# Order of VectorE's three operations in a scan step, and the tick of one expert output, in a two-layer MetaFormer kernel

## The chip, the cores and the metric

One core of a Trainium2 chip. The metric is the device time of one execution in microseconds, median of several runs. The kernel drives all engines itself: TensorE (PE, with its weight loads PEld), VectorE (DVE), ScalarE (ACT), GpSimd (POOL) and SyncE (SP, which issues the DMAs).

## What is computed

An input of 32 images of 56 x 56 x 64 passes two layers. Layer 0 adds a 3x3 convolution of the normalized input, then a mixture of 8 experts (hidden width 128, top 2 by a softmax router) on normalized tokens. Layer 1 adds a Mamba block along H (each of the W columns of an image is a sequence of 56), then a second mixture of 8 experts (hidden width 64, top 2). The core of the Mamba block, cut:

```python
x  = x + conv(ln(x));  t = t + moe0(ln(t))
xc, z = split(x_in @ W_in.T); xc = silu(conv1d(xc))
dt, B, C = softplus(...), ..., ...           # from xc
def step(h, inp):                            # D_INNER 128 channels, D_STATE 16 states
    dA_t, dBu_t, C_t = inp                   # dA = exp(dt*A), dBu = dt*xc*B
    h = dA_t * h + dBu_t
    y = einsum('bds,bs->bd', h, C_t)
    return h, y
x = x + rms(((y + xc * D_skip) * silu(z)) @ W_out.T);  t = t + moe1(ln(t))
```

## The kernel before, in words

Three images are in work at a time, as stages of one loop body: stage F (layer 0) of image i + 1, stage M (the Mamba block) of image i, stage B (rms, second mixture, store) of image i - 1. `ticks()` writes out by hand 128 ticks; each tick is a list of jobs, and every engine runs its own part of every job in that order, so each engine is one in-order queue, and semaphores tie the queues together. The loop over images repeats the list (`iterations`); only the first and last images are written out apart.

A tick is one scan step: the columns of an image are cut into 8 chunks (448 wide for chunks 0, 1, 4, 5, 336 for the others), each chunk has 16 states, and tick t = 16 k + s is state s of chunk k. For one step:

- TensorE's `broadcast` (L1344) puts row s of B into one of three PSUM banks `pB[t % 3]`. It is issued two ticks ahead, at the end of the tick (`spread`), and waits for the product of the bank's last user, step t - 3 (`g_done`).
- VectorE's `core` (L1134 to L1147): the product of the step before (`product(a, t - 1)`, L1131: the states times the row of C, from PSUM and `rows_b` to `state`), the B product of this step (L1143: `dtx` times the broadcast row, in the PSUM bank), and the scan (L1146, in the same bank). The scan waits for ScalarE's decay (L889) and for its B product, the product for its scan, for the row of C that a DMA brings (`rows_in`), and for a free `state` buffer out of four. At state 0 the B product also waits for `dtx` from GpSimd.
- GpSimd's `accumulate` (L688) adds the product of step t - 1 to `ysum`, in tick t.

Beside the steps, the ticks hold, on VectorE: the second half of the conv stack's copies in ticks 10 and 12 (L1000); reductions of the layer norms (ln1 L960, L963; ln4 L968, L970) in ticks 0, 6, 15, 21, 25, 29, 100, 104; the adds after the convolution (`conv_t`, L1022) in 16, 18 and 24; the gates of the Mamba block (`pre_gate` L1098, L1101 in ticks 6, 22, 38, ...; `pre_split` L1110 two ticks on; `pre_parts` L1117 two more; `post_gate` L1156, L1159 in ticks 2, 18, 34, ...; `post_sum` L983); the routers (`route`, L1040 to L1083, in ticks 27 to 31 for the second layer and 35 to 39 for the first); and the adds of the expert outputs (`y_t`, L1092). A job named early in a tick stands ahead of the step, a late one behind it.

The experts: for a pair of group j and expert e, TensorE makes the hidden layer (`expert_in`, L1280), ScalarE the GELU (L815), GpSimd multiplies by the routing weights that SP's DMAs spread over partitions (`expert_weigh`, L696), TensorE adds up the output in `pY` (`expert_out`, L1293, L1297). After a group's last expert ScalarE copies it out (`y_copy`, L826), TensorE transposes it (`y_t`, L1307) and VectorE adds it to the tokens (L1092). f0 to f3 are the four groups of the first layer, b0 to b3 those of the second, f12 is expert 2 of group 1. `y_t` falls on ticks 43 (b0), 57 (f0), 73 (f1), 89 (f2), 99 (f3), 107, 115 and 123 (b1 to b3); its tick comes from the half tick of the last `expert_out`, and where it would fall on ticks 4 to 8 of a chunk it is put on tick 9 of it. The transposes of `y_t` take one of two PSUM banks `pM`, given out in turn to all such jobs (`SHARED`).

GpSimd also runs the big element-wise operations of the norms (L626, L632, L638, L641: 112 x 1792) and the softplus factors (L656, each behind a factor from ScalarE, L874).

Of the kernel before, what the change touches and what calls it, by code (L numbers as in the profile page):

```python
# [35 lines left out]
NG = len(GROUPS)  # L36
# [26 lines left out]
def ticks():  # L63
# [7 lines left out]
    def put_half(half, *job):  # L71
        (late if half % 2 else early)[half // 2].append(job)
# [83 lines left out]
    for tick, tag, n in WINDOWS:  # L156
        todo, pairs[tag] = pairs[tag][:n], pairs[tag][n:]
        span = 2 * (3 if tick % S == 0 else 5)
        for u, (st, *pair) in enumerate(todo):
            put_half(2 * tick + span * u // n, st, "expert_in", *pair)  # L160
        ahead = 0 if tag in started else 5
        started.add(tag)
        for u, (st, *pair) in enumerate(todo):
            half = max(2 * tick - 2 + ahead, free[-MSLOTS] if len(free) >= MSLOTS else 0)
            if tuple(pair[:2]) not in groups:
                groups.add(tuple(pair[:2]))
                put_half(half, st, "bias_in", *pair[:2])
            put_half(half, st, "mask_in", *pair)
            for wh in range(WH):
                half = 2 * tick + 3 + ahead + (S - ahead) * (WH * u + wh) // (WH * n)  # L170
                put_half(half + 1, st, "expert_weigh", *pair, wh)
            free.append(half + 2)
            half += 2
            put_half(half + 2, st, "expert_out", *pair)
            if pair[-1] == last[tag]:
                put_half(half + 3, st, "y_copy", *pair[:2])
                tick_ = half // 2 + 2
                put_half(2 * (S * (tick_ // S) + 9) if 4 <= tick_ % S <= 8 else 2 * tick_, st, "y_t", *pair[:2])
    assert not pairs["b"] and not pairs["f"]

# [6 lines left out]


TICKS = ticks()

SHARED = {"pre_in": ("xc", "z"), "pre_proj": ("bc", "dt"), "post_out": ("",), "cstack": ("",),
# [75 lines left out]
def build(nc, x, conv_w, conv_b, gate_w, gate_b, W1, b1, W2, b2, W_in, dconv_w, dconv_b, W_xproj, W_dt, b_dt,  # L267
          A_log, D_skip, W_out, ln_w, router_w, w1, bb1, w2, bb2, out):
    with ExitStack() as ctx:
# [137 lines left out]
        def upto(name, value):  # L407


            if isinstance(value, int) and value <= 0:  # L410
                return sems["loaded"], loads[0]
            return sems[name], value

        def nth(name, image, n=1):

            return upto(name, image * per[name] + n)
# [19 lines left out]
        def cols(k):  # L436

            wh, j0, n = CHUNKS[k]
            return wh, j0, n, n * TILE
# [476 lines left out]
        def _(dve):  # L916
# [203 lines left out]
            def product(a, t):  # L1120

                k = t // S
                n, old = cols(k)[-1], t - NST
                if old >= 0:
                    dve.wait_ge(*nth("acc_done", a, old // S * (S - 1) + max(old % S, 1)))
                else:
                    dve.wait_ge(*nth("acc_done", a, old % S - (S - 1)))
                dve.wait_ge(*nth("scan_done", a, t + 1))
                dve.wait_ge(*nth(f"rows_loaded{t // GS % CSLOTS}", a, 16 * (t // (GS * CSLOTS) + 1)))
                r = (CPARTS * (t % GS + 1) - 1) * n  # L1130
                dve.tensor_tensor(state[:, t % NST, :n], pB[t % BBANKS][:, :n], rows_b[:, t // GS % CSLOTS, r:r + n],  # L1131
                                  ALU.mult).then_inc(sems["g_done"], 1)

            def core(body, a, k, s):  # L1134
                n, t = cols(k)[-1], S * k + s
                h = pB[t % BBANKS][:, :n]

                if t:
                    product(a, t - 1)
                if s == 0:  # L1140
                    dve.wait_ge(*nth("dtx_done", a, k + 1))
                dve.wait_ge(*nth("B_ready", a, t + 1))
                dve.tensor_tensor(h, dtx[:, k % 2, :n], h, ALU.mult).then_inc(sems["dBu_done"], 1)  # L1143
                dve.wait_ge(*nth("decay_done", a, t + 1))
                dve.wait_ge(*nth("dBu_done", a, t + 1))
                dve.tensor_tensor_scan(out=h, data0=dA[:, s, :n], data1=h, initial=0.0, op0=ALU.mult,  # L1146
                                       op1=ALU.add).then_inc(sems["scan_done"], 1)  # L1147
# [4 lines left out]
            def post_gate(body, a, k):  # L1152
# [8 lines left out]
            parts = dict(ln1=ln1, ln4=ln4, rms1=rms1, post_sum=post_sum, cstack=cstack, mstack=mstack, conv_t=conv_t, route=route,  # L1161
                         y_t=y_t, pre_gate=pre_gate, pre_split=pre_split,
                         pre_parts=pre_parts, core=core, core_tail=core_tail, post_gate=post_gate)
            iterations(dve, lambda body: run_jobs(body, parts))

# [239 lines left out]
```

## Time and profile before

| | us |
|---|---|
| median of 3 runs | 14584.36 (14581.27 to 14587.92) |
| the profiled execution | 14578.06 |
| its span on the core | 14576.1 |
| mean granted TensorE clock | 0.696 |

The median says what the kernel costs; all other numbers come from the one profiled execution, which is 6 us below it. In a timeline each line is a start (us from the span's start), a duration, the engine, the line of the kernel, the operation and what it writes and reads; in brackets is how long the engine sat idle before it, and what ended that.

### The profile page before, as it was taken

The numbers are of one execution on the slowest core, as the hardware profiler recorded it, in microseconds if no ns is written. First come the engines' busy times: TensorE is split into PE (matmuls) and PEld (weight loads), VectorE is DVE, ScalarE is ACT, GpSimd is POOL, SyncE is SP. The second block draws the span as 40 slices with busy tenths as digits, with TensorE's granted clock in tenths as the row PEclk, the third lists the DMA queues.
The fourth block names the chain that finished last, engine by engine and source line by source line (L and its number), as shares of the span: only waits on it lengthen the run. The fifth ranks groups of instructions, "written<-read, shape, count | busy, mean of one in ns | idle before, by whom it ended". The sixth has DMA issues, their size and how long they took to land.

```text
span 14576.1 us, 164632 instructions
## 1 busy us (share of the span) xinstructions
PE 8576.6 (59%) x29383; PEld 3324.5 (23%) x29383; DVE 11267.6 (77%) x16877; ACT 8148.3 (56%) x15252; POOL 9716.7 (67%) x8859
## 2 busy tenths in 40 slices
PE   4566555665555655566555656555565555655555
PEld 2222222222222222222222222222222222222221
DVE  3877777777787777877777777778777787777886
ACT  3555555555555555555555555555555555655564
POOL 4666667666666666677666766666666667666675
PEclk7666667676766777667666766766676677766766
DMA  3444444544445443444444454444544444443443
GB/s 72 107 119 106 102 104 113 118 109 103 107 103 123 112 107 101 106 120 113 108 104 101 117 120 105 106 106 106 122 109 106 102 107 121 110 108 103 103 122 92
DMA packets 993603, 1575.67 MB, mean 108 GB/s; under 512 B 320400, under 2 KB 723008, under 8 KB 992320
## 3 DMA queue, kind: packets, MB, share of 16 engines
q1 hardware_dynamic: 992320, 1562.62, 43.8%
q14 instruction: 973, 7.97, 0.2%
q8 instruction: 310, 5.08, 0.1%
HBM read 1498.01 MB, written 64.23 MB: 107 GB/s over the span
## 4 chain that ended last, share of the span: by engine, by line
DVE 29%; issue 22%; PE 20%; POOL 10%; ACT 10%; DMA 4%; SPq 2%; DVEq 1%; POOLq 1%; ACTq 0%
DVE pB L1146 8%; PE pH L1280 6%; DVE pB L1143 6%; POOL hid L696 4%; DVE state L1131 4%; PE pY L1297 3%; POOL ysum L688 3%; PE pM L1332 3%; ACT dA L889 2%; ACT hid L815 2%; DMA rows_b<-rows_d 2%; DMA xin<-in_x_dram 2%; POOL lo L656 1%; DVE ysum L1156 1%; PE pB L1344 1%
## 5 line engine op out<-in xcount | busy, mean ns | idle before, releaser
L688 POOL TENSOR_TENSOR ysum<-ysum,state 128x448 f32<-128x448 f32 (+1 forms) x3584 | 3651.3, 1019 | 3310.2 <-DVE state L1131 3301.2
L1146 DVE TENSOR_TENSOR_SCAN pB<-dA,pB 128x448 f32<-128x448 f32 (+1 forms) x4096 | 4009.7, 979 | 433.2 <-DVE pB L1143 14.6
L696 POOL TENSOR_TENSOR hid<-hid,mask 128x448 f32<-128x448 f32 (+1 forms) x3072 | 3123.4, 1025 | 86.7 <-DMA mask<-weights_f_d 39.7
L1344 PE MATMUL pB<-bc,pickm 128*128 128x448 bf16 (+1 forms) x4096 | 1674.7, 421 | 2273.4 <-DVE state L1131 2253.1
L1143 DVE TENSOR_TENSOR pB<-dtx,pB 128x448 f32<-128x448 f32 (+1 forms) x4096 | 2300.6, 562 | 629.7 <-PE pB L1344 478.1
L889 ACT ACTIVATE dA<-dt,A 128x440 f32<-128x440 f32 (+1 forms) x4096 | 2151.8, 603 | 1013.5 <-POOL dt L669 735.3
L1131 DVE TENSOR_TENSOR state<-pB,rows_b 128x448 f32<-128x448 f32 (+1 forms) x4096 | 2309.1, 564 | 473.0 <-DMA rows_b<-rows_d 241.8
L815 ACT ACTIVATE hid<-pH,hbias_f 128x336 f32<-128x336 f32 (+1 forms) x2048 | 1087.3, 582 | 1160.9 <-PE pH L1280 1153.5
L1297 PE MATMUL pY<-hid,wout_f 128*64 128x448 f32 (+1 forms) x4096 | 1189.0, 669 | 867.7 <-POOL hid L696 866.5
L1344 PEld LDWEIGHTS pB<-bc,pickm 128*128 128x128 bf16 x4096 | 428.8, 107 | 4619.5 <-DVE state L1131 3434.3
L1280 PE MATMUL pH<-dual_f,win_f 64*128 64x448 f32 (+1 forms) x4096 | 1245.8, 693 | 392.1 <-ACT hid L815 385.4
L656 POOL TENSOR_TENSOR lo<-lo,fac 128x448 f32<-128x448 f32 (+1 forms) x768 | 786.1, 1024 | 729.0 <-ACT fac L874 728.5
L815 ACT ACTIVATE hid<-pH,hbias_b 128x336 f32<-128x336 f32 (+1 forms) x1024 | 544.9, 583 | 735.5 <-PE pH L1280 732.2
L718 ACT ACT_TABLE_LOAD x719 | 922.5, 1283 | 12.7
L1280 PE MATMUL pH<-dual_b,win_b 64*128 64x336 f32 (+1 forms) x2048 | 722.1, 796 | 214.3 <-ACT hid L815 214.2
L1238 PE MATMUL pY<-cst,cw 128*64 128x336 f32 (+1 forms) x3072 | 688.6, 574 | 218.3 <-ACT square L789 116.0
L1092 DVE TENSOR_TENSOR x<-pM,x 112x512 f32<-112x512 f32 (+1 forms) x256 | 159.7, 624 | 811.1 <-PE pM L1307 811.0
L1297 PE MATMUL pY<-hid,wout_b 128*64 128x336 f32 (+1 forms) x2048 | 612.8, 688 | 113.6 <-POOL hid L696 113.6
L856 ACT ACTIVATE rest<-pM 32x448 f32<-32x448 f32 (+1 forms) x256 | 124.2, 485 | 962.0 <-PE pM L1332 962.0
L688 POOL TENSOR_TENSOR ysum<-state 128x448 f32<-128x448 f32 (+1 forms) x256 | 261.1, 1020 | 515.1 <-DVE state L1131 515.1
L1280 PEld LDWEIGHTS pH<-dual_f,win_f 64*128 64x128 f32 x4096 | 388.1, 232 | 947.7 <-ACT hid L815 711.6
L1332 PE MATMUL pM<-xc,wx 128*128 128x448 f32 (+1 forms) x512 | 404.9, 893 | 329.8 <-DVE xc L1098 329.4
(177 smaller groups left out, 14175.3 us busy)
## 6 DMA issues: line engine op xcount, KB each, us to landing
rows_b<-rows_d SPq DMA_DIRECT2D x1024, 448.0 KB, 5.0
rows_b<-rows_d SPq DMA_DIRECT2D x1024, 336.0 KB, 4.7
mask<-weights_f_d SPq DMA_DIRECT2D x1024, 224.0 KB, 4.6
mask<-weights_f_d SPq DMA_DIRECT2D x1024, 168.0 KB, 4.4
mask<-weights_b_d SPq DMA_DIRECT2D x512, 224.0 KB, 4.4
mask<-weights_b_d SPq DMA_DIRECT2D x512, 168.0 KB, 3.5
xin<-in_x_dram SPq DMA_DIRECT2D x128, 196.0 KB
residual_d<-x SPq DMA_DIRECT2D x32, 784.0 KB, 4.9
```

Of the source, the lines that this page charges most:

```text
L656: TT(lo[:, :n], lo[:, :n], by[:, :n], ALU.mult).then_inc(sems["dt_product"], 1)
L688: TT(ysum[:, k % 2, :n], before, state[:, t % NST, :n], ALU.add).then_inc(sems["acc_done"], 1)
L696: TT(hid[:, slot, :n], hid[:, slot, :n], mask[:, m, wh, :n], ALU.mult).then_inc(sems["weighed"], 1)
L718: act.preload_act_table_set(tables)
L815: go(hid[:, WH * slot + wh, :n], pH[wh][:, :n], ACT.Gelu, bias=hbias[t][:, e:e + 1]).then_inc(sems["gelu_done"], 1)
L889: go(seqs(dA[:, s, :], n)[:, :, 1:H], seqs(dt[:, :], n)[:, :, 1:H], ACT.Exp, scale=A[:, s:s + 1]).then_inc(sems["decay_done"], 1)
L1131: dve.tensor_tensor(state[:, t % NST, :n], pB[t % BBANKS][:, :n], rows_b[:, t // GS % CSLOTS, r:r + n], ALU.mult).then_inc(sems["g_done"], 1)
L1143: dve.tensor_tensor(h, dtx[:, k % 2, :n], h, ALU.mult).then_inc(sems["dBu_done"], 1)
L1146: dve.tensor_tensor_scan(out=h, data0=dA[:, s, :n], data1=h, initial=0.0, op0=ALU.mult, op1=ALU.add).then_inc(sems["scan_done"], 1)
L1280: i = mm(pH[wh][:, :m], win[t][rs, e * 128:(e + 1) * 128], dual[t][rs, c0:c0 + m], start=True, stop=True)
L1297: i = mm(pY[wh * C:wh * C + C, :m], wout[t][:, e, :], hid[:, slot + wh, :m], start=False, stop=False, skip_group_check=True)
L1344: mm(bank[:, :m], pickm[:, s:s + 1].broadcast_to([128, 128]), bc[:, k % 2, :m], start=True, stop=True).then_inc(sems["B_ready"], 1)
```

## The change

In VectorE's step the product of the step before goes from ahead of the B product to behind it: B product t, product t - 1, scan t. No operation is added or taken away, and no wait. In `ticks()`, the `y_t` of the first layer's groups, except the last, is put two ticks later before the rule of ticks 4 to 8 is applied.

```diff
             if pair[-1] == last[tag]:
                 put_half(half + 3, st, "y_copy", *pair[:2])
-                tick_ = half // 2 + 2
+                tick_ = half // 2 + (4 if tag == "f" and pair[1] < NG - 1 else 2)
                 put_half(2 * (S * (tick_ // S) + 9) if 4 <= tick_ % S <= 8 else 2 * tick_, st, "y_t", *pair[:2])
...
-                if t:
-                    product(a, t - 1)
                 if s == 0:
                     dve.wait_ge(*nth("dtx_done", a, k + 1))
                 dve.wait_ge(*nth("B_ready", a, t + 1))
                 dve.tensor_tensor(h, dtx[:, k % 2, :n], h, ALU.mult).then_inc(sems["dBu_done"], 1)
+                if t:
+                    product(a, t - 1)
                 dve.wait_ge(*nth("decay_done", a, t + 1))
                 dve.wait_ge(*nth("dBu_done", a, t + 1))
```

## Rows read from the trace of the kernel before

**Rows 1.** The page, first part: busy us, share of span, instructions.
```profile
PE 8576.6 (59%) x29383; PEld 3324.5 (23%) x29383; DVE 11267.6 (77%) x16877; ACT 8148.3 (56%) x15252; POOL 9716.7 (67%) x8859
```
**Rows 2.** Waits of VectorE: us in total, times, longest.
```profile
DVE x L1092 <- PE pM L1307: 811.0, 231, 32.8
DVE pB L1143 <- PE pB L1344: 478.1, 318, 3.2
```
**Rows 3.** Timeline of VectorE, undisturbed 448-wide steps.
```profile
7189.67 1.10 DVE L1146 TENSOR_TENSOR_SCAN pB<-dA,pB 128x448 f32<-128x448 f32 x1
7190.67 1.05 DVE L1156 SCALAR_TENSOR_TENSOR ysum<-xc,dskip,ysum 128x336 f32<-128x336 f32 x1
...
7195.26 0.62 DVE L1131 TENSOR_TENSOR state<-pB,rows_b 128x448 f32<-128x448 f32 x1
7195.80 0.62 DVE L1143 TENSOR_TENSOR pB<-dtx,pB 128x448 f32<-128x448 f32 x1
7196.52 1.10 DVE L1146 TENSOR_TENSOR_SCAN pB<-dA,pB 128x448 f32<-128x448 f32 x1
7197.71 0.62 DVE L1131 TENSOR_TENSOR state<-pB,rows_b 128x448 f32<-128x448 f32 x1
```
**Rows 4.** Timeline, a 336-wide scan and an independent operation behind it.
```profile
7144.88 0.86 DVE L1146 TENSOR_TENSOR_SCAN pB<-dA,pB 128x336 f32<-128x336 f32 x1
7145.64 0.66 DVE L1098 SCALAR_TENSOR_TENSOR xc<-pM,dcb,xc 128x448 f32<-128x448 f32 x1
```
**Rows 5.** Line L960 in 6900 to 8000 us: three images, first and last start.
```profile
L960 DVE TENSOR_REDUCE stat_c<-xin x3: 2019/2020/2020, 6935.2 to 7833.5; 112x28 f32<-112x1792 f32 x3
```
**Rows 6.** Timeline of GpSimd, ticks 8 to 10: first and last of four.
```profile
6964.10 1.13 POOL L688 TENSOR_TENSOR ysum<-ysum,state 128x448 f32<-128x448 f32 x1 [1.32 <-DVE state L1131]
...
6972.46 3.58 POOL L632 TENSOR_TENSOR xh_f<-xh_f,stat_c 112x1792 f32<-112x1792 f32 x1
```
**Rows 7.** Timeline, tick 24.
```profile
7023.77 0.51 DVE L1110 TENSOR_TENSOR rest<-pM,bc 64x336 f32<-64x336 f32 x1
7024.43 0.51 PE L1249 MATMUL pM<-ident,square 128*112 128x128 f32 x3 [2.14 <-DVE rest L1110]
```
**Rows 8.** Timeline of GpSimd, ticks 31 and 38; below, the chain of waits, tick 31.
```profile
7056.75 3.19 POOL L632 TENSOR_TENSOR xh_f<-xh_f,stat_t 112x1792 f32<-112x1792 f32 x1
7086.40 0.89 POOL L688 TENSOR_TENSOR ysum<-ysum,state 128x336 f32<-128x336 f32 x1 [3.13 <-DVE state L1131]
...
7057.15 3.05 DVE score L1069
```
**Rows 9.** Timeline of all engines, ticks 57 to 60.
```profile
7155.56 0.65 PE L1307 MATMUL pM<-ident,ychan 128*112 128x128 f32 x4 [3.53 <-ACT ychan L826]
7156.24 0.69 DVE L1092 TENSOR_TENSOR x<-pM,x 112x512 f32<-112x512 f32 x1 [4.96 <-PE pM L1307]
...
7157.74 1.16 ACT L815 ACTIVATE hid<-pH,hbias_f 128x448 f32<-128x448 f32 x2 [2.24 <-PE pH L1280]
...
7160.87 1.49 POOL L656 TENSOR_TENSOR lo<-lo,fac 128x448 f32<-128x448 f32 x1 [2.48 <-ACT fac L874]
...
7165.78 0.46 PE L1344 MATMUL pB<-bc,pickm 128*128 128x336 bf16 x1
```
**Rows 10.** Timeline, product 59 and its accumulation, from two answers.
```profile
7163.44 0.50 DVE L1131 TENSOR_TENSOR state<-pB,rows_b 128x336 f32<-128x336 f32 x1
...
7173.74 0.90 POOL L688 TENSOR_TENSOR ysum<-ysum,state 128x336 f32<-128x336 f32 x1
```
**Rows 11.** Timeline, product 66.
```profile
7192.81 0.62 DVE L1131 TENSOR_TENSOR state<-pB,rows_b 128x448 f32<-128x448 f32 x1 [0.55 <-DMA rows_b<-rows_d]
```
**Rows 12.** Timeline, tick 71: the projection and ScalarE behind it.
```profile
7203.23 0.99 PE L1332 MATMUL pM<-xc,wx 128*128 128x448 f32 x2 [2.03 <-DVE xc L1098]
...
7204.34 0.53 ACT L856 ACTIVATE rest<-pM 32x448 f32<-32x448 f32 x1 [0.94 <-PE pM L1332]
```
**Rows 13.** Timeline of TensorE, tick 103.
```profile
7304.98 1.46 PE L1332 MATMUL pM<-xc,wx 128*128 128x336 f32 x2 [1.36 <-DVE xc L1098]
```

## The prediction

> **What bounds the kernel now.** I read the page's busy times first. VectorE is busy for 77% of the span, GpSimd for 67%, and no engine is full [rows 1], so the end is set by stretches with different limits, and VectorE's share says little by itself. Next, VectorE's waits: the largest are for the transposes of the expert outputs at L1092 (811 us over 231 waits) and for the broadcast of B at L1143 (478 us over 318) [rows 2]. In these places something else is late, and a faster VectorE only waits longer. Then the timeline of VectorE where nothing interrupts it. A 448-wide step takes 2.45 us: product to B product 0.54, B product to scan 0.72, scan to product 1.19 [rows 3]. The two pairs in which the second operation reads what the first wrote have a hole: the scan starts 0.10 us after the listed end of its B product, the product 0.09 after its scan. An operation that needs nothing from its forerunner starts before the listed end: 0.54 after an operation of 0.62, and 1.00 after a scan of 1.10 [rows 3]. The 336-wide scan lets an independent follower start after 0.76 [rows 4]. One image of the loop takes (7833.5 - 6935.2) / 2 = 449 us [rows 5]. So I followed the chain of waits through one image (6935 to 7385 us) and ask, at each hand-over between engines, how the new order moves it.
>
> **The step.** B product, product of the step before and scan no longer have a dependent neighbour, so a 448-wide step should take 1.00 + 0.54 + 0.54 = 2.08 us: 0.37 saved, 0.18 of it ahead of the scan and 0.19 behind it. A step with another VectorE operation behind its scan has only the first hole to lose and saves 0.18. The pairs B product to product and product to scan stand nowhere in the trace. Their bounds are 0.54 (the nearest pair, product to B product: the same kind of operation, shape and mix of PSUM and SBUF) and 0.72 (behind a wait). I take 0.54; with 0.72 twice, the step takes 2.44 and nothing is saved.
>
> The rows therefore say that an independent operation need not wait for the one ahead to end. [...]
>
> Against this stands a price. After a scan the product used to start 1.19 later; now the next B product goes first, and it starts at 1.00 + 0.54 = 1.54. Where VectorE comes out of a wait or another operation and the old product is the first thing due, it starts 0.54 later (336 wide: about 0.42). GpSimd's accumulation and TensorE's broadcast two steps on wait for it. It is also queued now behind the B product's wait for the broadcast. SyncE's row loads wait for products five steps old and are not reached.
>
> **The sum over one image**, in the order of time; each stretch counts only if the chain of waits runs through VectorE there.
>
> Steps 7 to 10: GpSimd waits 1.32 us for product 7 and then runs accumulation, two rms operations and the normalization without a gap until 6976.0, which release the conv stack [rows 6]. Product 7 starts behind B product 7, product 6, scan 7 and B product 8: 2.62 instead of 2.45 us. Loss 0.2.
>
> Steps 11 to 24 are VectorE's on the chain from the conv stack's copies to L1110, whose end TensorE awaits, after 2.14 us of idle time, for the third conv transpose [rows 7]. Seven of the fourteen steps have nothing behind the scan (11, 13, 14, 17, 19, 20, 23): 7 x 0.37 + 7 x 0.18 = 3.85. TensorE is nearly full there with conv matmuls, but meets VectorE at the first transposes' adds and at the variance of step 21, so part of the gain moves it too. Bounds 2.1 (its idle time alone) and 3.7; I take 3.0.
>
> Steps 25 to 31: all have another operation behind the scan, six times 0.18 = 1.1. In step 31 VectorE's L1069, two SBUF inputs, takes 3.05 us against a GpSimd normalization of 3.19 that began 0.4 earlier [rows 8]: it ends when GpSimd does. GpSimd starts after product 30, which now comes 0.54 later, so about 0.3 goes back. Gain 0.8.
>
> These rows show one engine held for the other's whole operation. The Trainium skill, SBUF — State Buffer, section "Who interferes with whom", says the same of a VectorE operation with two SBUF inputs against a reading GpSimd operation, whichever issues first; by it L1069 could slip ahead where its start passes GpSimd's, and the 0.3 would not be lost.
>
> Steps 37 to 40, second routing: the same collision twice, GpSimd's work begins with the accumulation that waits 3.13 us for product 37 [rows 8]. Twice 0.42 later, two or three times 0.18 back: between -0.9 and +0.5, taken -0.5.
>
> Expert output f0. Of the first layer's four groups the formula moves only this one, from tick 57 to 59: group 1 lands on 73 and group 2 on 89 either way, by the rule that puts ticks 4 to 8 of a chunk on 9, and group 3 is excepted. The move takes four transposes and their weight loads and one VectorE add, and no DMA, past TensorE's expert inputs f12 and f13, post_out 2, expert output f10 and the broadcasts for 59 and 60. Now TensorE stands 3.53 us at the transposes for ScalarE's copy, VectorE 4.96 at the add, ScalarE 2.24 for f12's hidden matmuls and GpSimd 2.48 for ScalarE's factor [rows 9]. With the transposes away, f12 need not wait for the copy: ScalarE goes on straight after it, so up to 2.2 us earlier. But the transposes then stand between the broadcast for 60 and expert input f14, and cost 0.65 there [rows 9]. And VectorE's wait does not vanish: at tick 59 its add stands ahead of B product 59 and behind the same busy TensorE, whose broadcast for 60 is issued at 7165.78 [rows 9]; less 2.2 and plus 0.6 the add starts near 7164.2, 8 us later than before, and VectorE, there early, still waits some 5 us. Products 58 and 59 come late, which GpSimd's queue covers, as it is some 10 us behind the products there [rows 10]. Gain 2.2 - 0.65 = 1.5 at best, 0 at worst; taken 1.0.
>
> Steps 66 to 70: product 66 waits 0.55 us for the rows' DMA [rows 11]; B product 67 now fills that (0.72), and three steps save 0.37 each: 1.8. What follows, the projection, finds TensorE idle for 2.03 us but ScalarE for 0.94 only [rows 12]. Taken 0.8, between 0.5 and 1.8.
>
> Steps 99 to 102, from the add of f3 to the projection, for which TensorE idles 1.36 us [rows 13]: four times 0.18 and two times 0.19, 1.1.
>
> Step 106: GpSimd's chain starts from the first product behind an expert output: loss 0.4. At steps 72 and 88 the same delay falls on a GpSimd that next waits for ScalarE, and costs nothing; without that cover, 0.5 each.
>
> Sum: -0.2 + 3.0 + 0.8 - 0.5 + 1.0 + 0.8 + 1.1 - 0.4 = 5.6 us per image, 179 us over 32 images. The profiled execution is 14578.06 us with a span of 14576.1, 6 us below the median of 14584.36: 14578 - 179 = 14399, and with the two single savings of 0.37 behind ScalarE's decays (steps 54 and 118) left out above, rounded, **14,390 us**. Low ends: -0.2 + 2.1 + 0.5 - 0.9 + 0 + 0.5 + 0.7 - 0.4 = 2.3, or 14,504. High ends: -0.2 + 3.7 + 1.1 + 0.5 + 1.5 + 1.8 + 1.1 + 0.4 = 9.9, or 14,261.
>
> **Rivals.** *Gains cut short.* The conv stretch is TensorE's and f0's wait only moves: those terms fall to 1 and 0, the sum to about 2.6 - 0.5, and the time is 14,510. For it: VectorE's long waits [rows 2] show how often another engine is last. Chance 0.14.
>
> *The hold stays.* Pairs take 0.72 even without a dependence, and only the prices remain: 0.2 to 0.5 at five hand-overs, about 2 us, against 1.0 from f0: 32 us slower, 14,610. Against it: every independent pair of rows 3 and 4. [...] Chance 0.05.
>
> *Slower through the broadcast.* Place: ticks 47 to 66, 81 and 97, where VectorE waits at L1143, 478.1 / 32 = 15 us an image [rows 2]. The product now waits along, and with it GpSimd's accumulation, which blocks the expert weighing behind it; that feeds TensorE, which is late already. It decides where GpSimd's backlog is shorter than that wait plus 0.54. If half of the 15 us comes through, 7.5 + about 3 for products late behind expert outputs, less 5 us of gains, is 5.5 us an image: 14,750. Against it: in that stretch GpSimd takes up product 59, written at 7163.44, only at 7173.74 [rows 10]. Chance 0.06.
>
> *All of it counts*: 128 x 0.18 + some 85 x 0.19 = 39 us an image, 13,330. That needs VectorE to be last everywhere, which rows 2 deny. Chance 0.01.
>
> **Chances.** Forecast with its own range 14,260 to 14,500: 0.74. About 0.2% (29 us) is what a measurement of this kernel tells from no change. Faster: 0.74, 0.01 and 0.10 of the first rival, whose 0.04 and 0.02 of the second fall within 0.2%: 0.85 and 0.06. Slower: the other 0.03 of the second and the third, 0.09. The range for 8 in 10 runs from the high ends to past the first rival's time, 14,250 to 14,540.
>
> **What would show it.** Right: steps of about 2.08 us (1.60 for 336), no idle time ahead of scans, TensorE's wait at L1249 for L1110 much shorter, VectorE's total wait at L1092 and L1143 larger, not smaller, the add of f0 still waiting. Wrong: steps still at 2.45; longer GpSimd waits for products in ticks 47 to 98; an image over 449 us.

## The result and the profile after

The changed kernel takes 14052.79 us (median of 4 runs, 14042.26 to 14067.7) against 14582.82 for the kernel before on the same chip: ratio 0.9635, 95% interval 0.962 to 0.965. It is 3.65% faster; the forecast was 14,390 us, 1.3%, and the low end of its range 14,250. The direction was right, the size too small by a factor of 2.8. The profiled execution of the changed kernel took 14061.96 us, 9 us over its median. Gains below are told per image, the share of the time saved times 14,576 us over 32 images: 16.6 us for the change, where the sum had 5.6.

The page of the changed kernel, first part (busy us, share of span, instructions); compare [rows 1]:

```profile
PE 8316.3 (59%) x29383; PEld 3253.3 (23%) x29383; DVE 10775.9 (77%) x16877; ACT 8130.9 (58%) x15252; POOL 9737.1 (69%) x8859
```

VectorE lost 492 us of busy time; TensorE lost 260 us with the same 29383 matmuls, which the forecast did not have. Waits of VectorE after (us in total, times, longest); L1141 is now the line of the B product:

```profile
DVE pB L1141 <- PE pB L1344: 953.0, 529, 3.6
DVE x L1092 <- PE pM L1307: 828.1, 226, 37.1
...
DVE stat_c L960 <- DMA xin<-in_x_dram: 152.1, 31, 6.4
```

and the last of them before:

```profile
DVE stat_c L960 <- DMA xin<-in_x_dram: 55.7, 31, 4.1
```

The wait for the broadcast doubled (478.1 in [rows 2]): a faster VectorE waits longer there, as foreseen. At the adds of the expert outputs it does not: 811.0 us became 828.1, 0.5 an image, while the image became 16.6 us shorter, so TensorE came to most of these transposes earlier too. The wait for the next image's input grew by 3.0 us an image. Timeline of VectorE after, bare 448-wide steps (B product, product, scan, next B product), then two successive 336-wide scans:

```profile
6950.75 0.60 DVE L1141 TENSOR_TENSOR pB<-dtx,pB 128x448 f32<-128x448 f32 x1
6951.27 0.62 DVE L1131 TENSOR_TENSOR state<-pB,rows_b 128x448 f32<-128x448 f32 x1
6951.80 1.09 DVE L1146 TENSOR_TENSOR_SCAN pB<-dA,pB 128x448 f32<-128x448 f32 x1
6952.79 0.60 DVE L1141 TENSOR_TENSOR pB<-dtx,pB 128x448 f32<-128x448 f32 x1
...
6927.84 0.85 DVE L1146 TENSOR_TENSOR_SCAN pB<-dA,pB 128x336 f32<-128x336 f32 x1
...
6929.41 0.85 DVE L1146 TENSOR_TENSOR_SCAN pB<-dA,pB 128x336 f32<-128x336 f32 x1
```

The step is 0.52 + 0.53 + 0.99 = 2.04 us instead of 2.45 [rows 3], and 1.57 for 336 columns (forecast 2.08 and 1.60). Each operation starts before the listed end of its forerunner, so both holes are gone. The image, by the first reduction of three images (compare [rows 5]), takes (7567.1 - 6701.7) / 2 = 432.7 us instead of 449:

```profile
L960 DVE TENSOR_REDUCE stat_c<-xin x3: 2019/2019/2020, 6701.7 to 7567.1; 112x28 f32<-112x1792 f32 x3
```

What the step gave was forecast well; where it counts was not. One view that shows TensorE following VectorE is that of TensorE's waits. In the kernel before:

```profile
PE pM L1332 <- DVE xc L1098: 329.4, 202, 2.8
PE pM L1307 <- ACT ychan L826: 277.4, 192, 3.5
```

and after:

```profile
PE pM L1307 <- ACT ychan L826: 191.9, 160, 2.9
PE pM L1332 <- DVE xc L1098: 176.6, 204, 2.8
```

TensorE waited for VectorE ahead of the Mamba block's projections (L1332) 202 times, six times an image (ticks 7, 39, 55, 71, 103 and 119) and 10.3 us in all, and now 5.5: 4.8 us less an image. The forecast counted two of these six, ticks 71 and 103, gave ticks 55 and 119 a single 0.37 each and the other two nothing. This wait is not the gain itself: in `e3_holes_back`, below, it falls to 6.7 us and the kernel is no faster.

### The profile page after: what moved, and what is told of

The parts are those of the page before. It is cut to its first block and busy times, and to the rows that moved or that the text cites. A ratio compares the mean times of both kernels' runs of the same rounds, so it can differ in the third digit from the quotient of the medians.

```text
span 14060.2 us, 164603 instructions
## 1 busy us (share of the span) xinstructions
PE 8316.3 (59%) x29383; PEld 3253.3 (23%) x29383; DVE 10775.9 (77%) x16877; ACT 8130.9 (58%) x15252; POOL 9737.1 (69%) x8859
## 5 line engine op out<-in xcount | busy, mean ns | idle before, releaser
L1146 DVE TENSOR_TENSOR_SCAN pB<-dA,pB 128x448 f32<-128x448 f32 (+1 forms) x4096 | 3959.4, 967 | 3.8
L696 POOL TENSOR_TENSOR hid<-hid,mask 128x448 f32<-128x448 f32 (+1 forms) x3072 | 3161.2, 1039 | 86.5 <-ACT hid L815 47.8
L1141 DVE TENSOR_TENSOR pB<-dtx,pB 128x448 f32<-128x448 f32 (+1 forms) x4096 | 2276.3, 556 | 1091.7 <-PE pB L1344 953.0
L1280 PE MATMUL pH<-dual_f,win_f 64*128 64x448 f32 (+1 forms) x4096 | 1179.0, 659 | 419.3 <-ACT hid L815 411.8
L1092 DVE TENSOR_TENSOR x<-pM,x 112x512 f32<-112x512 f32 (+1 forms) x256 | 159.7, 624 | 828.1 <-PE pM L1307 828.1
L1280 PE MATMUL pH<-dual_b,win_b 64*128 64x336 f32 (+1 forms) x2048 | 669.5, 741 | 207.5 <-ACT hid L815 207.5
L901 ACT ACTIVATE rsq<-pM 112x256 f32<-112x256 f32 (+1 forms) x256 | 90.6, 354 | 865.4 <-PE pM L1363 864.2
L1297 PEld LDWEIGHTS pY<-hid,wout_f 128*64 128x64 f32 x4096 | 239.9, 160 | 1444.3 <-POOL hid L696 1214.2
```

The costliest lines, as they stand in the source:

```text
L696: TT(hid[:, slot, :n], hid[:, slot, :n], mask[:, m, wh, :n], ALU.mult).then_inc(sems["weighed"], 1)
L1280: i = mm(pH[wh][:, :m], win[t][rs, e * 128:(e + 1) * 128], dual[t][rs, c0:c0 + m], start=True, stop=True)
L1297: i = mm(pY[wh * C:wh * C + C, :m], wout[t][:, e, :], hid[:, slot + wh, :m], start=False, stop=False, skip_group_check=True)
```

## The experiments

Two theories at the start. A: the gain is that of the two dependence holes, which count in more stretches than were forecast, and f0's move adds its own 1 to 4 us. B: the order brings the 4.6 us that the forecast gave it, and the rest is f0's move. Each kernel was timed against the kernel before on the same chip.

**The two parts alone.** `e1_order_only` is the change without the formula of the tick, `e2_move_only` the formula without the order:

```diff
-                tick_ = half // 2 + 2
+                tick_ = half // 2 + (4 if tag == "f" and pair[1] < NG - 1 else 2)
```

> The new order of the step, with f0's transposes and add on tick 57 as before. Theory A (the two dependence holes are gone, and that counts in more stretches than were forecast; f0's move brings 1 to 4 us an image by itself): 14,050 + 32 to 128, so 14,080 to 14,180 us. Theory B (the unforecast part of the gain is f0's move, the order brings only the forecast 4.6 us an image): 14,583 - 147 = about 14,430. If the two only bring their gain together: over 14,500.

> The old order of the step, with f0's transposes and add on tick 59. Theory A: a gain of 1 to 4 us an image, 14,455 to 14,550 us; the bare 448-wide step still takes 2.45 us. Theory B (the move is what was mis-sized): about 14,583 - 32 x 11 = 14,230. If f0's wait only moves, as the first rival has it: 14,583 within 15.

Measured: order alone 14144.81 us, ratio 0.9702 (0.9686 to 0.9718), 13.6 us an image; move alone 14470.42, ratio 0.9931 (0.9915 to 0.9948), 3.1. The two shares add up to 3.67%, the change has 3.65%: they are independent, B falls, and both parts are about three times their forecast (4.6 and 1.0).

**Where the move's gain comes from.** In the changed kernel TensorE goes from f12's hidden layer to f13's with only a broadcast between (timeline after, ticks 57 to 59):

```profile
6912.17 1.02 PE L1280 MATMUL pH<-dual_f,win_f 64*128 64x448 f32 x4 [2.09 <-ACT hid L815]
...
6913.19 0.53 ACT L826 ACTIVATE ychan<-pY 128x448 f32<-128x448 f32 x1
6913.61 1.15 ACT L815 ACTIVATE hid<-pH,hbias_f 128x448 f32<-128x448 f32 x2
...
6914.82 1.86 PE L1280 MATMUL pH<-dual_f,win_f 64*128 64x448 f32 x4 [1.37 <-ACT hid L815]
...
6921.90 1.06 PE L1307 MATMUL pM<-ident,ychan 128*112 128x128 f32 x4
...
6923.00 0.69 DVE L1092 TENSOR_TENSOR x<-pM,x 112x512 f32<-112x512 f32 x1 [6.98 <-PE pM L1307]
```

ScalarE's f12 starts right behind the copy, and TensorE waits for the copy no more; VectorE's add still waits, as forecast. The rows also show the two levels of the clock: four matmuls of the same form take 1.02 us at a granted clock of 1.00 (2.4 GHz), behind an idle 2.09, and 1.86 at 0.50 (1.2 GHz), behind another idle 1.37. By windows over scan 56 to scan 64 in five successive images of the kernel before (us; busy us of PE, PEld, DVE, ACT, POOL; granted clock as a share of 2.4 GHz, a mean over time at that level and at 1.2; DMA share, GB/s):

```profile
5797.90:5826.50 28.60, 17.85 (x56) 5.63 (x55) 17.65 (x28) 18.08 (x31) 17.31 (x17) 0.74 0.42 94
6248.00:6276.70 28.70, 17.83 (x57) 5.73 (x55) 17.42 (x28) 18.07 (x31) 17.40 (x17) 0.74 0.46 95
6699.00:6728.00 29.00, 20.63 (x56) 6.05 (x55) 17.76 (x29) 18.13 (x31) 17.34 (x17) 0.62 0.41 98
7149.80:7179.00 29.20, 19.60 (x56) 5.93 (x55) 16.74 (x28) 18.13 (x31) 17.30 (x17) 0.67 0.45 95
7597.80:7624.30 26.50, 15.53 (x57) 5.09 (x55) 16.46 (x28) 17.84 (x31) 16.96 (x17) 0.82 0.46 105
```

and in five of `e2_move_only`:

```profile
5754.80:5782.20 27.40, 18.80 (x57) 6.08 (x55) 16.49 (x28) 17.86 (x31) 17.00 (x17) 0.74 0.41 100
6200.90:6224.30 23.40, 14.43 (x57) 4.51 (x55) 16.49 (x29) 17.78 (x31) 16.98 (x17) 0.86 0.50 120
6646.30:6670.90 24.60, 14.62 (x56) 5.11 (x55) 16.52 (x29) 17.97 (x31) 17.05 (x17) 0.84 0.48 114
7092.70:7120.00 27.30, 18.86 (x57) 6.14 (x55) 16.51 (x28) 17.86 (x31) 16.99 (x17) 0.74 0.46 103
7540.10:7564.90 24.80, 14.69 (x57) 5.13 (x55) 16.54 (x29) 17.93 (x31) 17.07 (x17) 0.84 0.48 115
```

At one clock, 0.74, the move saves 28.65 - 27.35 = 1.3 us, what the forecast's working gives (1.0, at most 1.5). But the mean over the five falls from 28.4 to 25.5 us, 2.9, and with it the mean clock rises from 0.72 to 0.80: where TensorE no longer stands still for the copy (3.53 us in [rows 9]), more images run these ticks at the higher level, and TensorE's busy time falls from 18.29 to 16.28 us. (Over 29 images, all but the first two and the last: 28.5 to 24.8 us, 0.71 to 0.83.) The kernel before shows the same without an edit: its image at 0.82 takes 26.5 us, those at 0.74 take 28.65. That the clock brings the rest of the gain is read from such rows and was not run apart. Why one image gets 0.86 and another 0.74 these rows don't show.

`e9_f0_later` puts f0 on tick 61 (6 in place of 4 for group 0).

> The changed kernel with f0's transposes and add two more ticks later, on tick 61, behind f14 and f15. Theory (the move is worth what TensorE no longer waits at the transposes for ScalarE's copy, and that wait is gone on 59 already): the same as the change within 30 us, or better by the 0.65 to 0.86 us that the four transposes cost ahead of f14's matmuls, 14,025 to 14,055. Rival (it is VectorE's wait at the add, still 4 us on tick 59, that costs): with the add elsewhere the time moves by over 1.5 us an image either way, under 14,000 or over 14,100.

Measured 14031.84 us, ratio 0.9619 (0.9606 to 0.9632); the interval overlaps the change's. Where behind f12 the transposes stand hardly matters; VectorE's wait at the add (5.0 us before, 4.4 on tick 59, 3.6 on 61, means of 29 images) is not what the move is worth.

**The holes put back, the order kept.** `e3_holes_back`:

```diff
                 dve.tensor_tensor(h, dtx[:, k % 2, :n], h, ALU.mult).then_inc(sems["dBu_done"], 1)
                 if t:
+                    dve.wait_ge(*nth("dBu_done", a, t + 1))
                     product(a, t - 1)
+                    dve.wait_ge(*nth("g_done", a, t))
```

> The changed kernel, order and move as they are, but the product also waits for the end of its tick's B product and the scan for the end of that product, so that every pair in the step has a dependent neighbour's wait again. Theory A (the gain is the holes): the bare 448-wide step goes back to 2.4 us or more, with a third hole to 2.6, and the time goes back to that of the old order with the move or over it, 14,500 to 14,700 us. Rival (the order itself, B product ahead of product, brings the gain by serving TensorE's or the scan's releases earlier): it stays under 14,200.

Measured 14601.9 us, ratio 1.002 (1.001 to 1.003). Its timeline of VectorE (the scan is at L1148 there):

```profile
7194.49 0.63 DVE L1141 TENSOR_TENSOR pB<-dtx,pB 128x448 f32<-128x448 f32 x1 [1.61 <-PE pB L1346]
7195.34 0.62 DVE L1131 TENSOR_TENSOR state<-pB,rows_b 128x448 f32<-128x448 f32 x1 [0.22 <-DVE pB L1141]
7196.00 1.10 DVE L1148 TENSOR_TENSOR_SCAN pB<-dA,pB 128x448 f32<-128x448 f32 x1
7197.00 0.54 DVE L1158 SCALAR_TENSOR_TENSOR ysum<-xc,dskip,ysum 128x336 f32<-128x336 f32 x1
```

B product to product now takes 0.85, product to scan 0.66: 2.51 us with the 1.00 of the scan, as slow as the old step. The order and f0's place are those of the change, and nothing of the gain is left in the total. The holes are somewhat more than those of before: 2.51 against 2.45 us in a bare step, and both stand in every step, where before the second was missing behind 56 of 128. By the scans of its trace ticks 55 to 65 are 3.6 us an image shorter than before (3.8 in `e2_move_only`), and ticks 7 to 31 are 4.1 us longer. The wait of TensorE ahead of the projections (L1334 here) fell all the same:

```profile
PE pM L1334 <- DVE xc L1098: 213.4, 206, 2.8
```

So the order without the missing holes brings nothing, and most of its gain is the holes; whether it has a small share of its own, hidden by the extra holes here, stays open.

**The price at hand-overs.** `e4_first_where_late` keeps the old order in the 56 ticks of 128 where another VectorE operation stands between the two scans, so that product t - 1 is not 0.54 late there (LATE stands for the tuple of these ticks):

```diff
+                if t and t in LATE:
+                    product(a, t - 1)
...
-                if t:
+                if t and t not in LATE:
                     product(a, t - 1)
```

> The changed kernel, but in the 56 of 128 ticks in which another VectorE operation stands between the scan of the step before and this step's operations, the old order is kept (product, B product, scan). There only the hole ahead of the scan (0.18 to 0.20 us) comes back, and the product starts 0.54 us earlier after the other operation. Theory A (holes count, the price at hand-overs is small): 56 x 0.2 = 11 us an image at most, about half of it on the chain, so some 5 us an image slower than the change: 14,150 to 14,300 us. Rival (the 0.54 that products come later at hand-overs is a real price, 0.2 to 0.5 at five places): 1 to 2 us an image faster, 13,990 to 14,030.

Measured 14162.91 us, ratio 0.9713 (0.9697 to 0.9729): 3.6 us an image slower than the change. One hole of 0.18 less in those ticks is worth more than the prices there, taken together. In one stretch it is not: by the scans of the traces, ticks 103 to 114 take 0.6 us more than before in the change and 0.4 less here.

**The order by stretches.** Four kernels have the new order in one range of ticks each (the test is on t, as above) and the old one elsewhere, with f0 on 57.

> The kernel before with the new order in ticks 7 to 31 alone (the conv stretch and the second layer's routing), old order elsewhere. The forecast's terms for these ticks are -0.2 + 3.0 + 0.8 = 3.6 us an image, 115 us: 14,461. The trace of the order alone against that of before shows 4.0 us by the normalization of tick 31: 128 us, 14,448. If the conv stretch is TensorE's (first rival): 1 us an image, 14,540.

> The kernel before with the new order in ticks 32 to 58 alone. The forecast's terms: -0.5 for steps 37 to 40 and nothing for 43 to 55, a loss of 16 us: 14,592. By the trace of the order alone, in which f0's copy comes 7.5 us earlier and the normalization of tick 31 4.0: 3.5 us an image, 112 us: 14,464. If part of the later gain in that trace came from the steps before (steps 7 to 31 having moved the clock or a wait): between the two, 14,500 to 14,560.

> The kernel before with the new order in ticks 59 to 98 alone. The forecast's terms: 0.8 for steps 66 to 70, nothing else: 14,550. By the trace of the order alone (7.3 to 10.1 us from f0's add to tick 91): 2.8 us an image, 90 us: 14,486. If the price of late products counts at steps 72 and 88: 0.8 - 1.0, 14,582.

> The kernel before with the new order in ticks 99 to 127 and 0 to 6 alone. The forecast's terms: 1.1 - 0.4 + one left-out 0.4, 0.7 to 1.1 us an image: 14,541 to 14,554. By the trace of the order alone: 3.4 us an image, 109 us: 14,467.

| ticks | us | ratio, 95% interval | gain per image | forecast |
|---|---|---|---|---|
| 7 to 31 | 14470.12 | 0.9933 (0.9917 to 0.995) | 3.1 | 3.6 |
| 32 to 58 | 14497.1 | 0.9944 (0.9928 to 0.9961) | 2.6 | -0.5 |
| 59 to 98 | 14482.91 | 0.9936 (0.9919 to 0.9953) | 2.9 | 0.8 |
| 99 to 6 | 14506.6 | 0.9951 (0.9935 to 0.9968) | 2.2 | 0.7 |
| all | 14144.81 | 0.9702 (0.9686 to 0.9718) | 13.6 | 4.6 |

Ticks 7 to 31, with the convolution's stretch, came out as forecast within their interval of 0.8 us. The others did not. In ticks 59 to 98 the forecast capped the gain at ScalarE's idle time ahead of L856, 0.94 us [rows 12]. Timeline of ScalarE before, the same place one image earlier and one later:

```profile
6755.75 0.54 ACT L856 ACTIVATE rest<-pM 32x448 f32<-32x448 f32 x1 [3.15 <-PE pM L1332]
...
7650.79 0.53 ACT L856 ACTIVATE rest<-pM 32x448 f32<-32x448 f32 x1 [3.81 <-PE pM L1332]
```

The cap was read from one image, and its neighbours have 3.15 and 3.81; of 29 images, 7 have 0.6 to 1.4 there and 22 have 2.0 to 4.0. The gain measured is above even the high end of that term, 1.8.

The four shares sum to 10.8 us; the order everywhere has 13.6. Three unions were run to find the rest.

> The kernel before with the new order in ticks 7 to 58. The two parts alone gave 105 and 78 us: if they add up, 14,575 - 183 = 14,392. If they help each other at the seam of ticks 31 and 32 (the expert weighing starts earlier against the second layer's experts): under 14,360.

> The kernel before with the new order in ticks 32 to 98. The two halves alone gave 78 and 92 us, and the four stretches together 342 against 431 for the order everywhere. If the stretches add up and the missing 89 us lie elsewhere: 14,575 - 170 = 14,405. If stretches help each other at this seam (ticks 56 to 72, where TensorE's clock is raised or not): under 14,370.

> The kernel before with the new order in ticks 59 to 127 and 0 to 6. Its two parts alone gave 92 and 68 us (0.0064 and 0.0049 of the time), the order in ticks 7 to 58 gave 222 (0.0152), the order everywhere 434 (0.0298). If the missing part lies at the seam of ticks 98 and 99 or behind it: 0.0146, 213 us, 14,375. If it lies at the seams of this half with the other (58 to 59, 6 to 7): 0.0113, 165 us, 14,423.

Measured: ticks 7 to 58 14362.59 us, ratio 0.9848 (0.9834 to 0.9861), 6.9 us against 5.7 for its parts; 32 to 98 14371.27, 0.9851 (0.9837 to 0.9864), 6.8 against 5.5; 59 to 6 14393.73, 0.9873 (0.9858 to 0.9888), 5.8 against 5.1. The halves 7 to 58 and 59 to 6 sum to 12.7 of 13.6. So the surplus is spread over the seams, about 1 us at each, and none of them is larger than its uncertainty. What makes neighbouring stretches help each other stays open. The clock goes with it: the mean granted clock of the runs rose by 0.007 in the four stretches together and by 0.015 with the order everywhere, and in each union by more than in its parts.

**The other outputs.** In the changed kernel TensorE still stands 191.9 us ahead of transposes for ScalarE's copy, 6.0 an image. `e10_b_later` moves the second layer's outputs as well, `e13_b3_back` all of them but b3:

```diff
-                tick_ = half // 2 + (4 if tag == "f" and pair[1] < NG - 1 else 2)
+                tick_ = half // 2 + (2 if tag == "f" and pair[1] == NG - 1 else 4)
```

```diff
-                tick_ = half // 2 + (4 if tag == "f" and pair[1] < NG - 1 else 2)
+                tick_ = half // 2 + (2 if pair[1] == NG - 1 else 4)
```

> The changed kernel with the second layer's transposes and adds moved behind their copies too: b0 from tick 43 to 45, b1 from 107 to 109, b2 from 115 to 121 (by the rule of ticks 4 to 8), b3 from 123 to 125. Theory (such a move is worth TensorE's idle time ahead of the transposes): in the changed kernel that is 1.0 + 1.25 + 0.4 + 2.8 = 5.5 us an image at these four; f0's move brought 3.3 us for an idle time of 3.25; so up to 5.5, and where VectorE or GpSimd is last a part of it: 2 to 5.5 us, 13,877 to 13,990. Rival (in these ticks another engine is last, the idle time costs nothing): 14,053 within 25. If the adds now hold up what follows on VectorE: over 14,080.

> The changed kernel with b0, b1 and b2 moved to ticks 45, 109 and 121, and b3 left on 123. With b3 on 125 too, the trace showed the image 5 us earlier by tick 123 and only 1.7 us earlier at the next image's first reduction, whose wait for the input's load grew from 5.0 to 8.0 us. Theory (the load stands in SyncE's queue behind the store of the image, which waits for b3's add; with b3 at its old place the load comes as early as the rest): 4 us an image better than the change, 13,900 to 13,950, and the wait for the load at about 5 us. Rival (the load is bound by something else, so what is gained before is lost there again): no better than with b3 moved, 14,000 to 14,040, and the wait at 8 us or more.

Measured: 14020.77 us, ratio 0.9609 (0.9594 to 0.9625), with b3 moved, 1.2 us an image better than the change, under the 2 expected; 13901.46, ratio 0.9537 (0.9523 to 0.955), without. Timeline of `e10_b_later`, b3's add, the store and the next load on SyncE, and the first reduction of that input:

```profile
7082.55 0.56 DVE L1092 TENSOR_TENSOR x<-pM,x 112x384 f32<-112x384 f32 x1 [0.43 <-PE pM L1307]
...
7083.28 3.30 SPq L522 DMA_DIRECT2D out_dram<-x  x4
...
7092.48 3.24 SPq L516 DMA_DIRECT2D xin<-in_x_dram  x4
...
7101.57 2.02 DVE L960 TENSOR_REDUCE stat_c<-xin 112x28 f32<-112x1792 f32 x1 [8.66 <-DMA xin<-in_x_dram]
```

and of `e13_b3_back`:

```profile
7032.16 0.56 DVE L1092 TENSOR_TENSOR x<-pM,x 112x384 f32<-112x384 f32 x1 [0.58 <-PE pM L1307]
...
7032.90 3.20 SPq L522 DMA_DIRECT2D out_dram<-x  x4
...
7041.15 3.61 SPq L516 DMA_DIRECT2D xin<-in_x_dram  x4
...
7051.15 2.02 DVE L960 TENSOR_REDUCE stat_c<-xin 112x28 f32<-112x1792 f32 x1 [4.81 <-DMA xin<-in_x_dram]
```

From the end of b3's add to the reduction it takes 18.5 and 18.4 us: the store waits for the add, the load stands behind the store (and one load of rows) in SyncE's queue. Moved to tick 125, b3's add takes the load along, and VectorE waits 8.66 us instead of 4.81. With b3 in its place the moves of b0, b1 and b2 are worth 4.5 us an image over the change, and this version is faster than both kernels.

## Why the forecast missed

**The step** was right: 0.41 saved against 0.37. No idle time stands ahead of scans, VectorE's waits at the broadcast grew, f0's add still waits. The Trainium skill, VectorE: DVE Perf Modes, section "The DRAIN you can't avoid", says that the next operation does not start until the pipe is empty, and that one that is not held starts earlier. This trace agrees with the second half: independent operations listed at 0.60 to 0.62 us follow each other after 0.52 and 0.53.

**Where the step counts** is what failed. The time from scan to scan, as a mean over 28 images of each trace, tells stretch by stretch what the order brought (us an image, a minus is a loss; the last column is the kernel with the new order in that range alone):

| ticks | forecast | order everywhere | order in that range |
|---|---|---|---|
| 7 to 10 | -0.2 | -0.2 | -0.2 |
| 11 to 24 | 3.0 | 3.9 | 3.8 |
| 25 to 31 | 0.8 | 0.15 | 0.0 |
| 37 to 40 | -0.5 | 0.6 | 0.6 |
| 41 to 46 | nothing | 2.4 | 2.4 |
| 66 to 72 | 0.8 | 3.0 | 3.3 |
| 99 to 102 | 1.1 | 1.3 | 1.3 |
| 103 to 114 | -0.4 | -1.1 | -0.8 |
| 115 to 118 | 0.4 | 1.4 | 1.4 |
| 123 to 6 | nothing | 0.1 | -0.1 |

Of the 13.0 us that this adds up to over all ticks, five stretches (11 to 24, 41 to 46, 66 to 72, 99 to 102 and 115 to 118) bring 12.0, where the forecast had 5.3; the ticks that the table leaves out bring 1.4.

**Steps 11 to 24 and 25 to 31** (3.0 and 0.8) hold together within the interval, but by luck of two opposite errors, as the table shows, and not by the sign that was named: TensorE's wait at L1249 for L1110 [rows 7] was to become much shorter, and by the grouped lines its total fell only from 46.7 to 39.7 us. TensorE was moved along with VectorE instead. At step 31 L1069 did slip ahead of GpSimd (timeline after):

```profile
6819.09 0.62 DVE L1069 TENSOR_TENSOR score<-score,small 112x224 f32<-112x224 f32 x1
6819.43 3.33 POOL L632 TENSOR_TENSOR xh_f<-xh_f,stat_t 112x1792 f32<-112x1792 f32 x1
6819.75 3.26 DVE L1070 TENSOR_TENSOR first<-first,score 112x224 f32<-112x224 f32 x1
```

It took 0.62 us instead of 3.05 [rows 8], in line with the Trainium skill, SBUF — State Buffer, section "Who interferes with whom". But the next operation with two SBUF inputs, L1070, took 3.26 in its place (0.39 before), in all of 29 images: the hold changed its victim, and nothing was won.

**Steps 37 to 58** is where the sum failed first: a price of -0.5 and no term for ticks 41 to 53 measured 2.6 together. The premise was that at the waits of [rows 2] a faster VectorE only waits longer. In ticks 41 to 46 VectorE does wait, 7.7 us an image at b0's add and ahead of L1117, and yet these ticks became 2.4 us shorter while the waits stayed at 7.4, so TensorE and ScalarE came earlier as well. Timeline of scans 41 and 47 in one image of the kernel before, and below in one of `e6_order_32_58`:

```profile
7100.20 0.86 DVE L1146 TENSOR_TENSOR_SCAN pB<-dA,pB 128x336 f32<-128x336 f32 x1
...
7121.35 0.86 DVE L1146 TENSOR_TENSOR_SCAN pB<-dA,pB 128x336 f32<-128x336 f32 x1
```

```profile
6622.89 0.85 DVE L1148 TENSOR_TENSOR_SCAN pB<-dA,pB 128x336 f32<-128x336 f32 x1
...
6641.27 0.85 DVE L1148 TENSOR_TENSOR_SCAN pB<-dA,pB 128x336 f32<-128x336 f32 x1
```

TensorE's waits ahead of the projections of ticks 39 and 55 fell there from 1.5 and 1.6 us to 0.9 and 0.5 (means over 29 images); what share of the 2.6 they carry was not run apart. **Steps 66 to 70** (0.8) were cut by the cap that one image gave; ticks 66 to 72 measured 3.0 to 3.3. **Ticks 99 to 6** (0.7) measured 2.2: the four steps ahead of the projection of tick 119 had a single 0.37 and brought 1.4. What the last ticks of an image gain, 2.7 us from tick 123 on, is lost again by tick 6 in the wait for the next image's input.

**The prices** of the late product were in part right: 0.2 in ticks 7 to 10 as forecast, more than the forecast 0.4 behind step 106, and none in ticks 37 to 40, which gained 0.6. **f0** was mechanism right, size wrong: 1.3 at an equal clock against 1.0, 3.1 in all, with a higher clock. Of the rivals, the slower one through the broadcast did not come: its wait grew by 475 us, and the time fell all the same.

Three sums of the working are off and decide nothing: two savings of 0.37 over 32 images are 24 us, so its terms give 14,375 and not 14,390; the high end enters step 106's loss as a gain of 0.4; and 72 steps, not some 85, have nothing behind the scan.

## What to carry to other kernels

A wait of the engine that gets faster does not by itself make a stretch worth nothing: what releases the wait may follow the same engine, and then it comes earlier too, as in ticks 41 to 46. A shorter wait of another engine is no proof of a gain either: TensorE's at L1332 fell from 10.3 to 6.7 us in a kernel that was no faster. The time between the same two points of the loop, before and after, tells which stretch gave what. A cap read in one iteration is to be read in its neighbours before it enters a sum. And a job that depends on a copy issued just before it belongs a few jobs later in an in-order queue, unless something far away, here a load behind a store, hangs on its end.

## What the hardware showed unexpectedly

With the transposes moved, the granted clock of TensorE over ticks 56 to 64 rose (0.72 to 0.80 in the five images above), and the rise went with more than half of the 2.9 us that these ticks lost. On VectorE a neighbour that reads what its forerunner wrote started 0.18 us (behind a B product) and 0.19 us (behind a scan) later than an independent one [rows 3]. A hold between VectorE and GpSimd can pass from one VectorE operation to the next: 3.05 us on L1069 before, 3.26 on L1070 after.
